# A float32 output projection as two float16 products, with the context's remainder in idle rows

## The chip, the cores and the metric

One core of one Trainium2 chip. The metric is device microseconds of one launch, less is better; the numbers of a profile come from one profiled execution. PE is TensorE's matmuls and PEld its weight loads, DVE is VectorE, ACT ScalarE, POOL GpSimd, SP SyncE (it only issues DMAs here).

## The reference, cut to what matters

An audio tower of two layers over 32 samples, each of 384 tokens after dilation, 192 features wide. Layer 0 has segment attention, a gated linear attention and a mixture of 8 experts. Layer 1 has 12 heads of 16 features over quantised activations, then a GELU feed-forward. The change lies in the last step of layer 1's attention:

```python
logits = jnp.einsum('bhnd,bhmd->bhnm', Q, K)
attn = integer_approx_softmax(logits)
ctx = jnp.einsum('bhnm,bhmd->bhnd', attn, V)
ctx = ctx.transpose(0, 2, 1, 3).reshape(B, N, H * D)
return ctx @ Wo + bo          # H * D = 192 rows of Wo
```

## The kernel before

The kernel goes through four stages, with a barrier between them: a front stage (layer 0's attention and shared feed-forward, to about 1050 us), the routed experts (to about 1432 us), a combining stage, and layer 1 (from about 1600 us to the end). The order of work on each engine is written out by hand; each engine runs its queue in order, and semaphores tie the queues.

Layer 1 runs as a software pipeline. One step(b) per sample has 9 slots `s` (`NS`) of 4 heads `k`. In each quarter slot TensorE issues one transposed score matmul of sample b (`shifted_scores`) and one plain score matmul of sample b+1 (`scores`, for the row maxima); ScalarE turns the first into weights (`weights`, L2089), VectorE takes the maximum of the second (`maxima`, L2197). Both have two PSUM buffers, so TensorE can be two of them ahead. All other work is hung in at chosen places "k == 1" or "k == 3" of a slot: values times weights (`weigh_values`, L1915, after each slot), queries, keys and values of later samples, the output projection of sample f = b-1, its feed-forward (L338), and the second feed-forward product of sample e = b-2 (`ffn_out`, L1946).

The context leaves PSUM in three blocks j = 0, 1, 2 of 4 heads. `weigh_values` writes each head to 32 rows of which 16 are features, one is the sum of the weights and the rest repeat it (the values are stored in 32 columns per head, 16 of them ones). On VectorE `context_inverse` (L2206) transposes a block in 32x32 pieces to `ctt` and takes the reciprocal of the sums, `context` (L2212, L2217) multiplies the 16 features of each head and transposes `ctt` back to `cxT[j]`: 128 rows, 4 heads x (16 features and 16 idle rows), 384 tokens. Blocks 0 and 1 of sample b come in step(b) (slots 3 to 4 and 6 to 7), block 2 in step(b+1) (slots 0 to 1). `project_out` (L1923) multiplies the three blocks with `wo[:, 2:5]`, in which the idle rows are zero: token tiles 0 and 1 in slot 2 behind k = 3, token tile 2 in slot 3 behind k = 1, into the PSUM buffers `Q`. Then `add_attention` (L2224), `norm_statistics`, `deviation` on GpSimd (L1800, L1802), `normalise` (L2241), and in slot 5 the transposes of the normed sample (`norm_transposes`, L1930), which wait for `v1_ready`, the value scaling of the next sample (L2187), because they reuse its PSUM buffer.

GpSimd's queue in a step: `maxima_parts` (L1782 to L1794), `add_bias` (L1764), three `split`s of queries and keys into float16 halves (a cast L1771, a subtraction L1773), `deviation`, `statistics` (L1758), `maxima_parts` of the next sample.

Of the kernel before, what the change touches and what calls it, by code (L numbers as in the profile page):

```python
# [17 lines left out]
P = 128  # L18
# [92 lines left out]
def tower(nc, x, w_a, w_b, we_a, we_b, w_down_e, wq_a, wq_b, w_down0, w_out1, w_o, consts, params, out):  # L111
# [15 lines left out]
    with ctx:  # L127
# [241 lines left out]
        s_const = sig("const_landed", 3 * 16)  # L369
        s_weights = sig("weights_landed", 3 * 16)  # L370
# [3 lines left out]
        s_prep = sig("prepared", 22)  # L374

        with nc.Block() as block:
            @block.sync
            def _(sp):
                sp.dma_start(cst[:], consts).then_inc(s_const.sem, 16)
                sp.dma_start(par[:], params).then_inc(s_const.sem, 16)  # L380
                sp.dma_start(wo[:], w_o).then_inc(s_const.sem, 16)
                sp.wait_ge(s_const.sem, s_const.nth(0))

            @block.vector
            def _(dve):
                dve.wait_ge(s_const.sem, s_const.nth(0))
                nc.vector.tensor_copy(id16[:], ident).then_inc(s_prep.sem, 1)
                nc.vector.tensor_tensor(ahead[:], mask, ident, ALU.subtract).then_inc(s_prep.sem, 1)
                nc.vector.tensor_scalar(neg_bf[:], par[:, V_BF:V_BF + 1], -1.0, None, ALU.mult).then_inc(s_prep.sem, 1)
                nc.vector.tensor_scalar(neg_sg[:], par[:, V_SG:V_SG + 1], -1.0, None, ALU.mult).then_inc(s_prep.sem, 1)  # L390
                nc.vector.tensor_copy(filled[:], cst[:, K_CAP:K_CAP + E0]).then_inc(s_prep.sem, 1)
                nc.vector.memset(absmax[:], 0.0).then_inc(s_prep.sem, 1)
                nc.vector.memset(everyone[:], 1.0).then_inc(s_prep.sem, 1)
                nc.vector.memset(largest[:], 0.0).then_inc(s_prep.sem, 1)
                for p in range(2):
                    nc.vector.tensor_scalar(mark[p][:, :, :, 0], cst[:, K_OWN:K_OWN + 2 * NT].rearrange("p (t i) -> p t i", i=2),
                                            float(2 * N * (p - 2)), None, ALU.add).then_inc(s_prep.sem, 1)
# [3 lines left out]
                last.then_inc(s_prep.sem, 1)  # L401
                nc.vector.memset(nobody[:, :, :, 1], 0.0).then_inc(s_prep.sem, 1)

            @block.gpsimd
            def _(pool):
                for padded in (xs, xsT_b, qd, kd, hnT_b):
                    nc.gpsimd.memset(padded[:], 0.0).then_inc(s_prep.sem, 1)
                nc.gpsimd.memset(ones[:], 1.0).then_inc(s_prep.sem, 1)
                nc.gpsimd.memset(nothing[:], 0.0).then_inc(s_prep.sem, 1)
                nc.gpsimd.memset(neghalf[:], -0.5).then_inc(s_prep.sem, 1)  # L410
                nc.gpsimd.memset(prob[:], 0.0).then_inc(s_prep.sem, 1)
                nc.gpsimd.memset(vals[:, :, D:D + 1], 1.0).then_inc(s_prep.sem, 1)
# [4 lines left out]
        xsTa_ready = sig("xsTa_ready")  # L417
        xsTb_ready = sig("xsTb_ready")
# [8 lines left out]
        ln_stat = [sig(n, 2) for n in ("ln0_stat", "ln1_stat", "ln2_stat")]  # L427
        ln_rstd = [sig(n, 2) for n in ("ln0_rstd", "ln1_rstd", "ln2_rstd")]
# [22 lines left out]
        hnTa_ready = sig("hnTa_ready")  # L451
        hnTb_ready = sig("hnTb_ready")
# [41 lines left out]
        with nc.Block() as block:  # L494
# [86 lines left out]
            def _(pool):  # L581
# [14 lines left out]
                def front_rstd(b, n):  # L596
                    pool.wait_ge(ln_stat[n].sem, ln_stat[n].nth(b))
                    stand(pool)
                    nc.gpsimd.tensor_scalar(vars_[n][:], mvs[n][:, :, 1], 1e-5, None, ALU.add).then_inc(ln_rstd[n].sem, 1)
                    pool.wait_ge(ln_rstd[n].sem, ln_rstd[n].nth(b, 1))  # L600
                    nc.gpsimd.tensor_tensor(rstds[n][:], vars_[n][:], neghalf[:], ALU.pow).then_inc(ln_rstd[n].sem, 1)
# [53 lines left out]
            def _(pe):  # L655
# [18 lines left out]
                def segment_scores(q):  # L674
                    pe.wait_ge(xsTa_ready.sem, xsTa_ready.nth(q))
                    pe.wait_ge(xsTb_ready.sem, xsTb_ready.nth(q))
# [57 lines left out]
                def project_out(l):  # L734
                    pe.wait_ge(hnTa_ready.sem, hnTa_ready.nth(l))
                    pe.wait_ge(hnTb_ready.sem, hnTb_ready.nth(l))
# [110 lines left out]
            def _(act):  # L847
# [5 lines left out]
                def copy_segments(q):  # L853
                    act.wait_ge(xsT_psum.sem, xsT_psum.nth(q, 1))
                    nc.scalar.activation(xsT_a[:], F[0][:, 0:N], ACT.Copy).then_inc(xsTa_ready.sem, 1)
# [45 lines left out]
                def scale_and_shift(l):  # L901
                    act.wait_ge(xnT_psum[1].sem, xnT_psum[1].nth(l, 1))
                    nc.scalar.activation(hnT_a[:], L[0][:, 0:N], ACT.Identity, scale=par[:, V_GA:V_GA + 1],
                                         bias=par[:, V_BA:V_BA + 1]).then_inc(hnTa_ready.sem, 1)
# [59 lines left out]
            def _(dve):  # L964
# [9 lines left out]
                def statistics(b, n, src):  # L974
                    for t in range(NT):
                        last = nc.vector.bn_stats(sts[n][:, t, :], src[:, t, :])
                    last.then_inc(ln_stat[n].sem, 1)

                def aggregate(b, n):
                    dve.wait_ge(ln_stat[n].sem, ln_stat[n].nth(b, 1))  # L980
# [3 lines left out]
                    last.then_inc(ln_stat[n].sem, 1)  # L984

                def normalise(b, n, src, dst):
                    dve.wait_ge(ln_rstd[n].sem, ln_rstd[n].nth(b))
# [12 lines left out]
                def copy_segments(q):  # L1000
                    dve.wait_ge(xsT_psum.sem, xsT_psum.nth(q, 2))
                    nc.vector.tensor_copy(xsT_b[0:HALF], F[1][0:HALF, 0:N]).then_inc(xsTb_ready.sem, 1)
# [67 lines left out]
                def scale_and_shift(l):  # L1070
                    dve.wait_ge(xnT_psum[1].sem, xnT_psum[1].nth(l, 2))
                    nc.vector.tensor_scalar(hnT_b[0:HALF], L[1][0:HALF, 0:N], par[0:HALF, V_GB:V_GB + 1],
                                            par[0:HALF, V_BB:V_BB + 1], ALU.mult, ALU.add).then_inc(hnTb_ready.sem, 1)
# [170 lines left out]
        y_sent = [sig("y_even_sent", 64), sig("y_odd_sent", 64)]  # L1244
        NPAIR = NTILE // 2

        with nc.Block() as block:
# [100 lines left out]
            def _(act):  # L1348
# [16 lines left out]

                silus(0, 0)
# [15 lines left out]
            def _(dve):  # L1382
# [245 lines left out]
        cx_step = sig("cx_step", 2 * NT)  # L1628
        cx_ready = sig("cx_ready", NT)
# [26 lines left out]
        with nc.Block() as block:  # L1656
# [97 lines left out]
            def _(pool):  # L1754
# [48 lines left out]

                def step(b, attn, nxt, n2, n3, f):
# [35 lines left out]
            def _(pe):  # L1840
# [320 lines left out]
            def _(dve):  # L2161
# [48 lines left out]
                def context(b, j, first):  # L2210
# [47 lines left out]
                def step(b, par_, first, attn, nxt, n3, f, e):  # L2258
                    q0, q1 = par_, 1 - par_
                    for s in range(NS):  # L2260
                        for k in range(4):
# [23 lines left out]
                            if k == 3 and s == 4:  # L2285
                                if f is not None:
# [144 lines left out]
```

## Time and profile before

| what | value |
|---|---|
| median of 3 runs | 2884.92 us (2884.64 to 2887.78) |
| profiled execution, its own time | 2884.62 us |
| its span, first to last instruction | 2882.8 us |
| mean granted TensorE clock | 0.941 |
| PE busy | 2490.1 us, 86% |
| DVE busy | 2036.1 us, 71% |
| ACT busy | 1406.9 us, 49% |
| POOL busy | 1222.2 us, 42% |

The shares are means over stages with different limits. In the slices of the page that belong to layer 1 PE shows nine tenths, DVE eight, ACT six and POOL two. A PE record is as long as one matmul from its start to its modelled end, and neighbours overlap: what a row of matmuls costs is read from its start times, not from the mean duration. The chain of waits goes back from a last instruction to whatever released it, and counts each stretch of time once.

### The profile page before, as it was taken

The numbers are of one execution on the slowest core, as the hardware profiler recorded it, in microseconds if no ns is written. First come the engines' busy times: TensorE is split into PE (matmuls) and PEld (weight loads), VectorE is DVE, ScalarE is ACT, GpSimd is POOL, SyncE is SP. The second block draws the span as 40 slices with busy tenths as digits, with TensorE's granted clock in tenths as the row PEclk, the third lists the DMA queues.
The fourth block names the chain that finished last, engine by engine and source line by source line (L and its number), as shares of the span: only waits on it lengthen the run. The fifth ranks groups of instructions, "written<-read, shape, count | busy, mean of one in ns | idle before, by whom it ended". The sixth has DMA issues, their size and how long they took to land. (4 is left out here: it accounts for less than half of the span.)

```text
span 2882.8 us, 61511 instructions
## 1 busy us (share of the span) xinstructions
PE 2490.1 (86%) x17032; PEld 1620.7 (56%) x17033; DVE 2036.1 (71%) x5676; ACT 1406.9 (49%) x2863; POOL 1222.2 (42%) x1873
## 2 busy tenths in 40 slices
PE   4699999999999958999700289999999999999998
PEld 3578888878888735767500025554444444554545
DVE  4678888888888733333278478888888888888873
ACT  3334444444444313444323066666666666666664
POOL 1356666566666634666667222222222222222210
PEclk9799999999999979999855589999999999999999
DMA  3233232322323224555388222222222222222210
GB/s 123 76 118 88 72 88 70 82 82 74 89 71 89 68 84 121 135 132 138 99 266 258 62 64 76 73 68 74 75 75 71 72 70 71 73 73 71 75 47 18
DMA packets 338909, 261.61 MB, mean 91 GB/s; under 512 B 166848, under 2 KB 300000, under 8 KB 338720
## 3 DMA queue, kind: packets, MB, share of 16 engines
q1 hardware_dynamic: 312736, 219.75, 28.6%
q0 software_dynamic: 26112, 41.13, 4.4%
q8 instruction: 28, 0.46, 0.1%
q14 instruction: 33, 0.27, 0.0%
HBM read 105.46 MB, written 123.83 MB: 80 GB/s over the span
## 5 line engine op out<-in xcount | busy, mean ns | idle before, releaser
L2089 ACT ACTIVATE big<-ps,cst 128x384 int32<-128x384 f32 x1152 | 603.6, 577 | 265.7 <-PE ps L1901 263.3
L2197 DVE TENSOR_REDUCE negmax<-ps 128x1 f32<-128x384 f32 x1152 | 582.4, 547 | 123.7 <-PE ps L1879 119.9
L338 PE MATMUL ps<-ffx,wa_hi 128*128 128x384 f16 x1152 | 377.2, 328 | 8.2 <-DVE h L1152 5.9
L1782 POOL TENSOR_SCALAR nmf<-negmax 128x24 f32<-128x24 f32 x64 | 17.0, 266 | 579.1 <-DVE negmax L2197 579.1
L1915 PE MATMUL ps<-big 128*32 128x384 f32 x2304 | 246.4, 500 | 0.4 <-ACT big L2089 0.4
L918 ACT ACTIVATE silu<-ps 128x384 f32<-128x384 f32 x192 | 94.3, 491 | 252.8 <-PE ps L338 252.5
L782 PE MATMUL ps<-wdown,gu 128*128 128x192 f32 x1152 | 203.7, 328 | 1.8 <-DVE pos_odd L1123 1.1
L1441 DVE TENSOR_TENSOR gu<-ps,stacks 128x512 f32<-128x512 f32 x56 | 58.8, 1051 | 199.3 <-PE ps L1319 199.3
L338 PEld LDWEIGHTS ps<-ffx,wa_hi 128*128 128x128 f16 x1152 | 112.3, 97 | 145.8 <-issue 81.0
L782 PEld LDWEIGHTS ps<-wdown,gu 128*128 128x128 f32 x1152 | 189.8, 191 | 2.4 <-issue 1.2
L338 PE MATMUL ps<-ffx,wb_lo 128*128 128x384 f16 x576 | 188.2, 327 | 0.0
L338 PE MATMUL ps<-ffx,wb_hi 128*128 128x384 f16 x576 | 188.1, 326 | 0.0
L338 PE MATMUL ps<-ffx,wa_lo 128*128 128x384 f16 x576 | 187.9, 326 | 0.0
L1879 PE MATMUL ps<-stacks 48*128 48x384 f16 x576 | 166.4, 342 | 20.0 <-DMA stacks<-parts_scratch 13.4
L1845 PE MATMUL ps<-id,qnat 128*128 128x128 f16 x192 | 17.2, 229 | 183.0 <-DVE qnat L2181 182.7
L1901 PE MATMUL ps<-stacks 64*128 64x384 f16 x576 | 158.9, 331 | 17.4 <-ACT big L2089 12.2
L1901 PE MATMUL ps<-gu 64*128 64x384 f16 x576 | 157.3, 331 | 14.6 <-ACT big L2089 13.8
L1879 PE MATMUL ps<-gu 48*128 48x384 f16 x576 | 160.3, 332 | 0.6 <-DVE negmax L2197 0.6
L1331 PE MATMUL ps<-wdown_e,gu 128*128 x896 | 154.9, 326 | 2.4 <-issue 2.4
L1331 PEld LDWEIGHTS ps<-wdown_e,gu 128*128 128x128 f32 x896 | 148.6, 190 | 10.6 <-issue 2.7
L1298 POOL DMA_INDIRECT routed_y_scratch<-hid,owner_even x112 | 108.4, 968 | 62.9 <-issue 27.5
L1144 DVE TENSOR_TENSOR gu<-ps,silu 128x384 f32<-128x384 f32 x192 | 106.3, 553 | 40.3 <-ACT silu L918 26.7
(350 smaller groups left out, 6222.8 us busy)
## 6 DMA issues: line engine op xcount, KB each, us to landing
big<-routed_y_scratch SPq DMA_DIRECT2D x32, 576.0 KB, 4.9
h_scratch<-h SPq DMA_DIRECT2D x48, 288.0 KB, 4.4
h2r<-h_scratch SPq DMA_DIRECT2D x32, 288.0 KB, 4.2
base_scratch<-h SPq DMA_DIRECT2D x32, 288.0 KB
big<-base_scratch SPq DMA_DIRECT2D x32, 288.0 KB, 3.0
h_even<-h_scratch SPq DMA_DIRECT2D x32, 288.0 KB, 2.8
parts_scratch<-decay SPq DMA_DIRECT2D x96, 96.0 KB, 1.7
parts_scratch<-qk_min SPq DMA_DIRECT2D x192, 48.0 KB, 2.0
```

The lines of the kernel that those rows point to most:

```text
L338: last = nc.tensor.matmul(out_, w, a, start=i == 0, stop=i == len(terms) - 1)
L782: last = nc.tensor.matmul(D3[:, t, 0:D], gu[:, j, cols(t)], wdown0[:, j, :], start=j == 0, stop=j == HS0 - 1)
L918: nc.scalar.activation(silu[:, i % 2, :], G[i % 2][:, 0:N], ACT.Silu).then_inc(silu_ready.sem, 1)
L1144: nc.vector.tensor_tensor(gu[:, i, :], U[i % 2][:, 0:N], silu[:, i % 2, :], ALU.mult).then_inc(hid_ready.sem, 1)
L1298: nc.gpsimd.indirect_dma_start(yt_dram[:, :], to, y_tile[p][:, c, :], None).then_inc(y_sent[p].sem, 16)
L1331: last = nc.tensor.matmul(Y4[:, t, 0:D], h_tile[p][j][:, cols(t)], wdown_e[:, bass.ds(e + j, 1), :], start=j == 0, stop=j == 1)
L1441: nc.vector.tensor_tensor(fourth(h_tile[p][0]), by_token(UT[p]), by_token(s_tile[p][0]), ALU.mult).then_inc(hid1_ready.sem, 1)
L1879: nc.tensor.matmul(S[n % 2], st_[r, h // 2, cols(s % NT)], st_[r, NG + h // 2, :], start=True, stop=True).then_inc(s_psum.sem, 1)
L1901: nc.tensor.matmul(T[n % 2], st_[r, NG + h // 2, cols(s % NT)], st_[r, h // 2, :], start=True, stop=True).then_inc(sT_psum.sem, 1)
L1915: last = nc.tensor.matmul(ct[k * 32:k * 32 + 32], v1[par_][m][:, at:at + 2 * DH], pT[(4 * s + k) % 12].bitcast(F32), start=m == 0, stop=m ...
L2089: nc.scalar.activation(pT[n % 12], T[n % 2], ACT.Relu, scale=LOG2E * BITS, bias=cst[:, K_QSC:K_QSC + 1]).then_inc(p_ready.sem, 1)
L2197: nc.vector.tensor_reduce(negmax[:, s % NT, h % 2, h // 2:h // 2 + 1], S[n % 2], AX.X, ALU.max, negate=True).then_inc(max_ready.sem, 1)
```

## The change

It does five things.

1. The context is split into two float16 halves before the second transpose. On GpSimd `split_context` casts the 16 features of each head to `cx16[:, :, 0:16]` and writes the remainder (value minus cast) to `cx16[:, :, 16:32]`, the places that become the idle rows. It comes three times per sample and stands in GpSimd's queue behind the first `split` (j = 2 of sample f), behind `deviation` (j = 0) and at the end (j = 1).
2. `context` ends with the multiplication; the transpose, now of `cx16` in float16, is `turn_context`, which waits for the halves. In VectorE's queue it stands, for j = 2, in slot 2 behind k = 1 (before: slot 1, k = 1); for j = 0 in slot 4, k = 3 ahead of `normalise` (before: slot 4, k = 1); for j = 1 in slot 7, k = 3 (before: slot 7, k = 1).
3. `w_o` on the host gets each head's 16 rows twice, so that main part and remainder meet the same weights.
4. The weights are split once, in the expert stage: `wo_hi` by ScalarE at its start, `wo_lo` by VectorE at its end, both in tiles `xh` of the front stage. `project_out` multiplies each block with `wo_hi` and with `wo_lo`.
5. Pairs of semaphores are merged (`s_prep` into `passed`, `xsTa`/`xsTb`, `hnTa`/`hnTb`, `ln_stat`/`ln_rstd`, constants and weights), with each wait raised to the common count.

```diff
-        cxT = [xsT_a[:], xsT_b[:], probT[:].rearrange("p t n -> p (t n)")]
+        cxT = [w.bitcast(F16)[:, 0:N] for w in (xsT_a[:], xsT_b[:], probT[:].rearrange("p t n -> p (t n)"))]
+        cx16 = sb("cx16", [P, NH, 2 * DH], F16)
+        wo_hi, wo_lo = xh[0], xh[1]
...
+                nc.scalar.activation(wo_hi[:, :, 0:D], wo[:, 2:5, :], ACT.Copy).then_inc(wo_split.sem, 1)
                 silus(0, 0)
...
+                dve.wait_ge(wo_split.sem, wo_split.nth(0, 1))
+                nc.vector.tensor_tensor(wo_lo[:, :, 0:D], wo[:, 2:5, :], wo_hi[:, :, 0:D], ALU.subtract).then_inc(wo_split.sem, 1)
...
+                def split_context(b, j):
+                    pool.wait_ge(cx_step.sem, cx_step.nth(b, 2 * j + 2))
+                    c32 = ctt[:].rearrange("p (c i) -> p c i", i=2 * DH)[:, :, 0:DH]
+                    stand(pool)
+                    nc.gpsimd.tensor_copy(cx16[:, :, 0:DH], c32).then_inc(cx_split.sem, 1)
+                    pool.wait_ge(cx_split.sem, cx_split.nth(b, 2 * j + 1))
+                    nc.gpsimd.tensor_tensor(cx16[:, :, DH:2 * DH], c32, cx16[:, :, 0:DH], ALU.subtract).then_inc(cx_split.sem, 1)
+
                 def step(b, attn, nxt, n2, n3, f):
...
                     if n2:
-                        for i in range(3):
+                        split(b + 2, 0)
+                    if f is not None:
+                        split_context(f, 2)
+                    if n2:
+                        for i in range(1, 3):
                             split(b + 2, i)
                     if f is not None:
                         deviation(f)
+                    if attn:
+                        split_context(b, 0)
                     if n3:
                         statistics(b + 3)
                     if nxt:
                         maxima_parts(b + 1, 0)
+                    if attn:
+                        split_context(b, 1)
...
                     for t in range(first, end):
+                        o = Q[q][:, (t - first) * D:(t - first + 1) * D]
                         for j in range(NT):
-                            last = nc.tensor.matmul(Q[q][:, (t - first) * D:(t - first + 1) * D], cxT[j][:, cols(t)],
-                                                    wo[:, 2 + j, :], start=j == 0, stop=j == NT - 1)
+                            nc.tensor.matmul(o, cxT[j][:, cols(t)], wo_hi[:, j, 0:D], start=j == 0, stop=False)
+                            last = nc.tensor.matmul(o, cxT[j][:, cols(t)], wo_lo[:, j, 0:D], start=False, stop=j == NT - 1)
                     last.then_inc(wo1_psum.sem, 1)
...
                                             ALU.mult).then_inc(cx_step.sem, 1)
-                    dve.wait_ge(cx_step.sem, cx_step.nth(b, 2 * j + 2))
+
+                def turn_context(b, j, first):
+                    dve.wait_ge(cx_split.sem, cx_split.nth(b, 2 * j + 2))
                     if j == 0 and not first:
                         dve.wait_ge(wo1_psum.sem, wo1_psum.nth(b - 1))
-                    nc.vector.transpose(cxT[j], ctt[:]).then_inc(cx_ready.sem, 1)
+                    nc.vector.transpose(cxT[j], cx16[:].rearrange("p c i -> p (c i)")).then_inc(cx_ready.sem, 1)
...
+                            if k == 1 and s == 2 and f is not None:
+                                turn_context(f, 2, False)
...
                             if k == 3 and s == 4:
+                                if attn:
+                                    turn_context(b, 0, first)
                                 if f is not None:
                                     normalise(f, 1 - par_)
...
+                            if k == 3 and s == 7 and attn:
+                                turn_context(b, 1, first)
                             if k == 3 and s == 7 and n3:
                                 quantise(b + 3, 2)
...
-        w_o[:, 2 + j].reshape(4, 2, DH, D)[:, 0] = f(L1_attn_Wo)[j * HALF:(j + 1) * HALF].reshape(4, DH, D)
+        w_o[:, 2 + j].reshape(4, 2, DH, D)[:] = f(L1_attn_Wo)[j * HALF:(j + 1) * HALF].reshape(4, 1, DH, D)
```

## Rows read from the trace of the kernel before

**Rows 1.** Table by stretch: stretch, length, busy us per engine, clock, DMA share, GB/s.

```profile
2185.21:2222.68 37.47, 36.28 (x269) 18.69 (x265) 30.40 (x74) 25.28 (x51) 9.28 (x22) 1.00 0.27 72
2198.79:2207.29 8.50, 8.50 (x66) 5.39 (x63) 8.24 (x26) 3.94 (x8) 1.39 (x4) 1.00 0.00 1
```

**Rows 2.** Chain of waits: start, length, what, records; two pieces and the last sample's.

```profile
2194.21 2.15 PE ps L1923 x12
2197.58 1.17 PE ps L1923 x6
...
2854.76 3.19 PE ps L1923 x18
```

**Rows 3.** Order of time, even step, slot 2: start, length, engine, line, operation.

```profile
2192.80 1.01 DVE L2197 TENSOR_REDUCE negmax<-ps 128x1 f32<-128x384 f32 x2
...
2194.09 1.02 DVE L2197 TENSOR_REDUCE negmax<-ps 128x1 f32<-128x384 f32 x2 [0.28 <-PE ps L1879]
2194.14 0.59 PE L1923 MATMUL ps<-wo,xsT_a 128*128 128x192 f32 x2
```

**Rows 4.** Order of time, PE: float16 products of the value projection, then a score.

```profile
2202.54 0.26 PE L1862 MATMUL ps<-qa_hi,qT 128*128 128x192 f16 x1
...
2202.96 0.25 PE L1864 MATMUL ps<-qb_hl,qT 128*128 128x192 f16 x1
2203.14 0.33 PE L1901 MATMUL ps<-stacks 64*128 64x384 f16 x1
```

**Rows 5.** One line's instructions, L2217: ns min/median/max, first and last start.

```profile
L2217 DVE STREAM_TRANSPOSE xsT_a<-qd x32: 578/579/580, 1682.1 to 2833.7; 128x384 f32<-128x384 f32 x32
```

**Rows 6.** Order of time, DVE: a two-input operation of 384 elements.

```profile
2196.49 0.56 DVE L2224 TENSOR_TENSOR xs<-ps,h 128x384 f32<-128x384 f32 x1 [1.38 <-PE ps L1923]
```

**Rows 7.** Order of time, odd step, slot 2: second maximum and projection.

```profile
2230.14 1.02 DVE L2197 TENSOR_REDUCE negmax<-ps 128x1 f32<-128x384 f32 x2
...
2231.64 0.59 PE L1923 MATMUL ps<-wo,xsT_a 128*128 128x192 f32 x2
```

**Rows 8.** Order of time, POOL's casts and subtractions, and the context's multiplication.

```profile
2184.53 0.20 POOL L1786 CAST nm_b<-nmf 128x12 f16<-128x12 f32 x1 [0.17 <-POOL nmf L1782]
2184.81 0.22 POOL L1788 TENSOR_TENSOR nmr<-nmf,nm_b 128x12 f32<-128x12 f32 x1
...
2188.32 0.51 POOL L1771 CAST decay<-silu 128x384 f16<-128x384 f32 x1 [1.25 <-ACT silu L2080]
2188.64 0.39 DVE L2212 TENSOR_TENSOR qd<-qd,sinv 128x192 f32<-128x192 f32 x1
...
2188.91 0.91 POOL L1773 TENSOR_TENSOR decay<-silu,decay 128x384 f16<-128x384 f32 x1
```

**Rows 9.** Order of time, even step, slots 4 and 5: DVE ahead of the norm transposes.

```profile
2203.26 0.35 DVE L2212 TENSOR_TENSOR qd<-qd,sinv 128x192 f32<-128x192 f32 x1
...
2204.76 1.01 DVE L2197 TENSOR_REDUCE negmax<-ps 128x1 f32<-128x384 f32 x2
...
2206.82 0.41 DVE L2187 SCALAR_TENSOR_TENSOR big<-ps,qscale,par 128x192 f32<-128x192 f32 x1
...
2207.29 0.55 PE L1930 MATMUL ps<-cst,xn 128*128 128x128 f32 x3
```

**Rows 10.** Order of time, DVE, even step, slot 8: behind the quantising steps.

```profile
2220.27 1.02 DVE L2197 TENSOR_REDUCE negmax<-ps 128x1 f32<-128x384 f32 x2 [0.50 <-PE ps L1879]
```

**Rows 11.** Order of time, expert stage: ACT's first silu, DVE's and POOL's last.

```profile
1093.02 0.60 ACT L1353 ACTIVATE stacks<-ps 128x512 f32<-128x512 f32 x1 [35.43 <-PE ps L1319]
...
1415.44 1.06 DVE L1443 TENSOR_TENSOR gu<-ps,stacks 64x512 f32<-64x512 f32 x1 [0.61 <-ACT stacks L1355]
...
1431.07 0.96 POOL L1298 DMA_INDIRECT routed_y_scratch<-att,owner_odd  x1 [0.30 <-issue]
```

**Rows 12.** Order of time, the step without maxima: a POOL addition beside DVE.

```profile
2819.93 1.41 POOL L1764 TENSOR_TENSOR h<-h,par 128x576 f32<-128x576 f32 x1
...
2820.57 0.99 DVE L2212 TENSOR_TENSOR qd<-qd,sinv 128x192 f32<-128x192 f32 x1
```

More of the change, by code:

```diff
@@ L367, in staged @@
             return at[:, k * wide:k * wide + chunks[n][k][1].shape[1]]
-        s_const = sig("const_landed", 3 * 16)
-        s_weights = sig("weights_landed", 3 * 16)
+        s_const = sig("weights_landed", 3 * 16)
+        s_weights = Signal(s_const.sem, 3 * 16, 3 * 16)
         s_stage = [sig("staged_even", 32), sig("staged_odd", 32)]
@@ L386, in _ @@
                 dve.wait_ge(s_const.sem, s_const.nth(0))
[L387 to L394, printed above, removed]
+                nc.vector.tensor_copy(id16[:], ident).then_inc(passed, 1)
+                nc.vector.tensor_tensor(ahead[:], mask, ident, ALU.subtract).then_inc(passed, 1)
+                nc.vector.tensor_scalar(neg_bf[:], par[:, V_BF:V_BF + 1], -1.0, None, ALU.mult).then_inc(passed, 1)
+                nc.vector.tensor_scalar(neg_sg[:], par[:, V_SG:V_SG + 1], -1.0, None, ALU.mult).then_inc(passed, 1)
+                nc.vector.tensor_copy(filled[:], cst[:, K_CAP:K_CAP + E0]).then_inc(passed, 1)
+                nc.vector.memset(absmax[:], 0.0).then_inc(passed, 1)
+                nc.vector.memset(everyone[:], 1.0).then_inc(passed, 1)
+                nc.vector.memset(largest[:], 0.0).then_inc(passed, 1)
                 for p in range(2):
                     nc.vector.tensor_scalar(mark[p][:, :, :, 0], cst[:, K_OWN:K_OWN + 2 * NT].rearrange("p (t i) -> p t i", i=2),
-                                            float(2 * N * (p - 2)), None, ALU.add).then_inc(s_prep.sem, 1)
+                                            float(2 * N * (p - 2)), None, ALU.add).then_inc(passed, 1)
                 for e in range(2 * E0):
@@ L400, in _ @@
                                                    None, ALU.add)
-                last.then_inc(s_prep.sem, 1)
-                nc.vector.memset(nobody[:, :, :, 1], 0.0).then_inc(s_prep.sem, 1)
+                last.then_inc(passed, 1)
+                nc.vector.memset(nobody[:, :, :, 1], 0.0).then_inc(passed, 1)
             @block.gpsimd
@@ L406, in _ @@
                 for padded in (xs, xsT_b, qd, kd, hnT_b):
[L407 to L412, printed above, removed]
+                    nc.gpsimd.memset(padded[:], 0.0).then_inc(passed, 1)
+                nc.gpsimd.memset(ones[:], 1.0).then_inc(passed, 1)
+                nc.gpsimd.memset(nothing[:], 0.0).then_inc(passed, 1)
+                nc.gpsimd.memset(neghalf[:], -0.5).then_inc(passed, 1)
+                nc.gpsimd.memset(prob[:], 0.0).then_inc(passed, 1)
+                nc.gpsimd.memset(vals[:, :, D:D + 1], 1.0).then_inc(passed, 1)
         x_landed = sig("x_landed", 32)
         xsT_psum = sig("xsT_psum", 2)
-        xsTa_ready = sig("xsTa_ready")
-        xsTb_ready = sig("xsTb_ready")
+        xsT_ready = sig("xsT_ready", 2)
         scores0 = sig("scores0")
@@ L426, in tower @@
         h1_ready = sig("h1_ready")
-        ln_stat = [sig(n, 2) for n in ("ln0_stat", "ln1_stat", "ln2_stat")]
-        ln_rstd = [sig(n, 2) for n in ("ln0_rstd", "ln1_rstd", "ln2_rstd")]
+        ln_step = [sig(n, 4) for n in ("ln0_step", "ln1_step", "ln2_step")]
         xn_ready = [sig(n) for n in ("xn0_ready", "xn1_ready", "xn2_ready")]
@@ L450, in tower @@
         hn_step = sig("hn_step", 3)
-        hnTa_ready = sig("hnTa_ready")
-        hnTb_ready = sig("hnTb_ready")
+        hnT_ready = sig("hnT_ready", 2)
         wo_psum = sig("wo_psum")
@@ L596, in front_rstd @@
                 def front_rstd(b, n):
-                    pool.wait_ge(ln_stat[n].sem, ln_stat[n].nth(b))
+                    pool.wait_ge(ln_step[n].sem, ln_step[n].nth(b, 2))
                     stand(pool)
-                    nc.gpsimd.tensor_scalar(vars_[n][:], mvs[n][:, :, 1], 1e-5, None, ALU.add).then_inc(ln_rstd[n].sem, 1)
-                    pool.wait_ge(ln_rstd[n].sem, ln_rstd[n].nth(b, 1))
-                    nc.gpsimd.tensor_tensor(rstds[n][:], vars_[n][:], neghalf[:], ALU.pow).then_inc(ln_rstd[n].sem, 1)
+                    nc.gpsimd.tensor_scalar(vars_[n][:], mvs[n][:, :, 1], 1e-5, None, ALU.add).then_inc(ln_step[n].sem, 1)
+                    pool.wait_ge(ln_step[n].sem, ln_step[n].nth(b, 3))
+                    nc.gpsimd.tensor_tensor(rstds[n][:], vars_[n][:], neghalf[:], ALU.pow).then_inc(ln_step[n].sem, 1)
                 def scatter(b, p):
@@ L674, in segment_scores @@
                 def segment_scores(q):
-                    pe.wait_ge(xsTa_ready.sem, xsTa_ready.nth(q))
-                    pe.wait_ge(xsTb_ready.sem, xsTb_ready.nth(q))
+                    pe.wait_ge(xsT_ready.sem, xsT_ready.nth(q))
                     for t in range(NT):
@@ L734, in project_out @@
                 def project_out(l):
-                    pe.wait_ge(hnTa_ready.sem, hnTa_ready.nth(l))
-                    pe.wait_ge(hnTb_ready.sem, hnTb_ready.nth(l))
+                    pe.wait_ge(hnT_ready.sem, hnT_ready.nth(l))
                     for t in range(NT):
@@ L976, in statistics @@
                         last = nc.vector.bn_stats(sts[n][:, t, :], src[:, t, :])
-                    last.then_inc(ln_stat[n].sem, 1)
+                    last.then_inc(ln_step[n].sem, 1)
                 def aggregate(b, n):
-                    dve.wait_ge(ln_stat[n].sem, ln_stat[n].nth(b, 1))
+                    dve.wait_ge(ln_step[n].sem, ln_step[n].nth(b, 1))
                     stand(dve)
@@ L983, in aggregate @@
                         last = nc.vector.bn_aggr(mvs[n][:, t, :], sts[n][:, t, :])
-                    last.then_inc(ln_stat[n].sem, 1)
+                    last.then_inc(ln_step[n].sem, 1)
                 def normalise(b, n, src, dst):
-                    dve.wait_ge(ln_rstd[n].sem, ln_rstd[n].nth(b))
+                    dve.wait_ge(ln_step[n].sem, ln_step[n].nth(b))
                     for t in range(NT):
@@ L1244, in tower @@
         y_sent = [sig("y_even_sent", 64), sig("y_odd_sent", 64)]
+        wo_split = sig("wo_split", 2)
         NPAIR = NTILE // 2
@@ L1628, in tower @@
         cx_step = sig("cx_step", 2 * NT)
+        cx_split = sig("cx_split", 2 * NT)
         cx_ready = sig("cx_ready", NT)
```

9 lines of the change are left out of this document (4 added, 5 removed).

## The prediction

> **What bounds the kernel now.** I went from the stretch to the instruction. The table by stretch takes one whole step of the second layer's loop (one sample's attention, with the next samples' preparation interleaved): in 37.47 us TensorE is busy 36.28, VectorE 30.40, ScalarE 25.28 and GpSimd 9.28 [rows 1]. A busy TensorE need not be the bound, since matmul records overlap, so the chain of waits comes next: there the output projection stands with its whole length, 2.15 us for the piece of two token tiles and 1.17 us for the piece of one [rows 2]. The loop repeats exactly: the larger piece starts at 2194.14 and then at 2231.64, 37.50 us apart [rows 3, 7]. Last I read the order of time around both pieces, for who is free beside them. The second line of the table by stretch warns of a rival bound: from 2198.79 to 2207.29, behind the smaller piece, VectorE is busy 8.24 of 8.50 us [rows 1]. What TensorE gains counts only if VectorE can start that stretch earlier too and gets nothing more to do in it.
>
> **TensorE: 9 float32 products become 18 float16 products.** A float32 product of 192 columns is two records: the pieces are 12 and 6 records long for 6 and 3 products [rows 2]. In the larger one they advance by 2.15/12 = 0.18 us, gaps at its two ends included. The count of records stays 18; what changes is their spacing. The trace has float16 products of the very shape of the new ones, 128x192 with a 128x128 stationary, in the value projection: six start from 2202.54 to 2202.96, 0.42/5 = 0.084 us apart, and the next score matmul starts at 2203.14, so a piece of six takes 0.60 us [rows 4]. Twelve take 0.60 + 6 x 0.084 = 1.10. The pieces shrink by 2.15 - 1.10 = 1.05 and 1.17 - 0.60 = 0.57, together 1.62 us per sample. All of it is on the chain. The clock is granted in full in this step (1.00) [rows 1], the higher of its two levels, and TensorE stays as dense as before around the pieces; I cost it at nothing.
>
> **VectorE: the transpose moves, same count.** context() loses its 32x32 transpose and turn_context() has it, two to four half-slots later, now from float16. In float32 it takes 578 ns [rows 5]. No row has a 16-bit one. For the lower bound, two elements at a time: a two-input operation of 384 elements takes 0.56 us [rows 6], one of 192 takes 0.35 [rows 9], so 192 element times less are worth 0.2, which gives 378. The other end is a slowdown by as much, 778; but nothing in the rows makes smaller elements dearer. I take 578, the same instruction on the same number of elements (at 778 the stalls grow by 0.2 and the stretch behind by another 0.2, 12 us in all: 2854). The Trainium skill has both answers: its Vector Engine (DVE) Microarchitecture Reference, section 3.8, lets the transpose array sustain one element per cycle per lane, while VectorE: DVE Perf Modes, "What auto-detection actually checks", takes the packed two-element mode if every tensor is 16-bit. No row here decides between them; by the first the sum below stands, by the second the first rival comes.
>
> **Where it moves to, c = 2.** The turn now stands right ahead of the third pair of maxima in slot 2, and the projection waits for it. In the even step the second maximum ends at 2193.81, VectorE then sat idle until 2194.09, and the projection started at 2194.14. The transpose would run 2193.84 to 2194.42, and with 0.06 to the matmul TensorE starts at 2194.48: a new stall of 0.34. In the odd step the maximum ends at 2231.16, the turn at 2231.77, TensorE starts at 2231.83 against 2231.64: 0.19 [rows 3, 7]. Queued behind the turn are the two maxima of that slot, 0.3 later; they end (2195.4) before the shorter piece does (2195.6), so nothing else is late. The float16 halves are ready: GpSimd is free at 2189.82, context() ended at 2189.03, the pair takes about 1 us (below), and so they are there nearly 3 us before the turn [rows 8].
>
> **GpSimd: two operations three times per step.** Bounds: 12 elements take 0.20 (cast) and 0.22 (subtract), 384 take 0.51 and 0.91 [rows 8]. By the slope 192 take 0.35 and 0.55; with 0.08 between and 0.19 to begin, 1.2 us after context(). GpSimd has 28 us idle per step [rows 1]; the two later splits of queries and keys move by about 0.7 to 1 us, and with them their stores on SP and the row store behind these, whose landing the scores want only from slot 6 on: nothing. c = 0 is the tight place: context() ends at 2203.61, the halves are ready at about 2204.8. The maxima ahead of the turn end at 2205.77, 0.58 sooner once the transpose ahead of them is gone, 2205.2: 0.4 us are left. There the turn stands ahead of normalise() instead of behind context(): same sum of work by the next wait, the last value scaling at 2207.23, for which TensorE's 2207.29 waits with no slack [rows 9]. So this costs 0, up to 0.05. c = 1: the turn now stands one pair of maxima later, together with the third quantising step, so two pairs of maxima come up to 0.58 later; ahead of 2220.27 VectorE sat idle 0.50, so at most 0.1 gets past that point, and the score matmuls run two maxima ahead: nothing [rows 10].
>
> **The rest.** The split of the weights is one ScalarE copy and one VectorE subtraction of 576 elements in the expert stage. ScalarE idles 35.43 us ahead of its first silu there, and VectorE's last product ends at 1416.5 while GpSimd's scatters go on to 1432.0 [rows 11]: 0; a microsecond if that cover were gone. The merged semaphores keep each wait's condition. The duplicated rows of w_o change no size.
>
> **The sum.** 30 samples in steps that pair even and odd: 15 x (2 x 1.62 - 0.34 - 0.19) = 15 x 2.71 = 40.7. In the step without maxima VectorE is free and the full 1.62 comes. The last sample's 18 records (3.19 on the chain [rows 2]) shrink to 1.60, but GpSimd's 1.2 us now lie in the open: 0.5 net. Together 42.8. From the profiled execution's own 2884.6 us (its span is 2882.8; the median of the three runs, 2884.9, is 0.3 from it) that gives 2842 us. Its own range, with up to 0.15 per step either way, is 2838 to 2847.
>
> **Rivals.** (1) The 16-bit transpose takes 378 ns. The stalls fall to 0.14 and 0: 15 x 3.10 + 1.6 + 0.7 = 48.8, so 2836. For it: two 2-byte operands. Against: nothing in the rows. (2) VectorE gives part back between 2198.79 and 2207.29, where it has 0.26 us idle and TensorE waits for its end. What does it: GpSimd's new reads beside a VectorE operation. A two-input one from SBUF took 0.99 instead of 0.35, while a GpSimd addition ran from 2819.93 to 2821.34 [rows 9, 12]: 0.65 lost. Against it: beside the new pair at c = 0 VectorE reads scores and values from PSUM. At 0.65 a step: 30 x (1.355 - 0.65) + 2.1 = 23.3, so 2861. The rule in the Trainium skill, SBUF — State Buffer, section "SBUF: two separate sides", that this shared port pair is an exclusive lock held for the whole instruction, agrees with the 0.99; it speaks against this change, as its GpSimd work is new, though by it too the PSUM readers go free. (3) Slower: two float16 products with the same stationary do not pack, each taking as long as a float32 record, 0.18. Then the pieces keep their length and the stalls remain: 15 x 0.53 = +8, so 2893. It decides from a spacing of 0.084 + 1.355/18 = 0.159. Against: six real products at 0.084, with no worse spaced though each has its own stationary [rows 4]. (4) The saving is absorbed by a wait I have not seen, and nothing is left: 2885.
>
> **Chances.** Forecast 0.60; (1) 0.18; (2) 0.15; (3) 0.04; (4) 0.03. A measurement of this kernel tells about 0.2%, 6 us, from no change: faster by more is the forecast, (1) and (2), 0.93; within it 0.03; slower 0.04. The range takes in (1) and (2) with their spread: 2832 to 2864; only (3) and (4) and some tails are out.
>
> **What would show it.** The projection as 18 float16 records of 192 columns per step, 0.084 apart, its pieces near 1.1 and 0.6 us; TensorE idle 0.2 to 0.35 us ahead of the larger piece, released by the turn's transpose; that transpose at 578 (or 378) ns; a step of 36.1 to 36.2 us instead of 37.5; VectorE's share up, with the same work in less time. Wrong: VectorE's turn idle on a GpSimd wait at c = 0, or a two-input VectorE operation stretched in every step, or TensorE waiting longer at 2207.29's matmul.

## The result, and the profile of the changed kernel

The changed kernel takes 2874.8 us (median of seven runs, 2867.0 to 2883.7), the kernel before on the same chip 2885.5 us (seven runs). The ratio is 0.9964, with a 95% interval of 0.9952 to 0.9975. It is faster, but by 10.6 us and not by 42.8: a quarter of the forecast gain came, and the time lies outside the range. The profiled execution took 2874.73 us, its span is 2872.9.

The page of the changed kernel, its lines on busy time, instruction queues, the chain's shares and VectorE's maxima:

```profile
span 2872.9 us, 61983 instructions
...
PE 2457.7 (86%) x17032; PEld 1571.2 (55%) x17033; DVE 2026.1 (71%) x5677; ACT 1410.4 (49%) x2864; POOL 1300.9 (45%) x2065
...
q14 instruction: 93, 0.76, 0.1%
...
PE 36%; issue 3%; DVE 3%; ACT 2%; DMA 0%; SPq 0%; POOL 0%; DVEq 0%; POOLq 0%; ACTq 0%
...
L2215 DVE TENSOR_REDUCE negmax<-ps 128x1 f32<-128x384 f32 x1152 | 582.1, 547 | 178.5 <-PE ps L1896 131.0
```

The same lines of the kernel before:

```profile
span 2882.8 us, 61511 instructions
...
q14 instruction: 33, 0.27, 0.0%
...
PE 39%; ACT 2%; DVE 2%; issue 1%; DMA 0%; SPq 0%; POOL 0%; POOLq 0%; DVEq 0%; ACTq 0%
...
L2197 DVE TENSOR_REDUCE negmax<-ps 128x1 f32<-128x384 f32 x1152 | 582.4, 547 | 123.7 <-PE ps L1879 119.9
```

Three things to see. The maxima cost the same 582 us, but the idle time ahead of them grew by 55 us while the part that waits for TensorE grew only by 11. The chain holds 3% of "issue", time in which an engine waits for nothing that the profile shows, where it held 1%. And queue 14, which carries instructions, moved 93 packets instead of 33.

The table by stretch for three steps in a row (columns as in [rows 1]) says that this is not spread evenly:

```profile
1992.43:2028.34 35.91, 34.68 (x265) 16.97 (x263) 29.00 (x72) 25.24 (x51) 11.75 (x28) 1.00 0.28 75
2028.34:2069.16 40.82, 37.72 (x266) 17.64 (x267) 31.11 (x76) 25.62 (x51) 11.87 (x28) 0.92 0.25 67
2069.16:2105.06 35.90, 34.67 (x265) 16.97 (x262) 28.99 (x72) 25.25 (x51) 11.74 (x28) 1.00 0.29 76
```

The first and the third are below the forecast step of 36.1 to 36.2. Only the one between is long, with the same instructions in it, and so it is every second step: twelve of them take 37.8 to 40.8 us, eleven of these over 39. The loop's body holds two steps, so the long one comes once per pass. The first steps (35.9, 36.1, 35.9, up to 1804 us) and the last are not long: no jump back lies in them.

The chain of waits of the changed kernel around one jump (start, length, what; "DVEq" is VectorE's sequencer, L2362 the condition of the loop), and VectorE's waits between 2000 and 2700 us (us in total, times, longest):

```profile
2025.86 0.19 DVE negmax L2215
2026.06 3.94 issue
2030.00 0.06 DVEq L2362
...
2030.73 0.50 PE ps L1896
```

```profile
DVE negmax L2215 <- PE ps L1896: 54.3, 77, 2.0
DVE negmax L2215 <- issue: 31.9, 9, 3.7
```

The chain has nothing but "issue" from 2026.06, while VectorE's sequencer is at the loop's condition, to 2030.00. Nothing that it waits for is shown. The maximum that was still running ends at 2026.41, and VectorE's next starts at 2030.12, 3.71 us idle (order of time):

```profile
2025.39 1.02 DVE L2215 TENSOR_REDUCE negmax<-ps 128x1 f32<-128x384 f32 x2
2030.12 2.17 DVE L2215 TENSOR_REDUCE negmax<-ps 128x1 f32<-128x384 f32 x4 [3.71 <-issue]
```

In the kernel before the waits view of the same stretch has no such line for VectorE. The packets of queue 14 lie at these jumps: the view of DMA has two of them from 2026.06 to 2030.00, inside the gap, and five in all up to 2101.30, just before the next jump. Between 1850 and 2650 us the changed kernel has 54, the kernel before none.

```profile
q14 instruction: 2, 0.02, 1.9%
q14 instruction: 5, 0.04, 0.2%
q14 instruction: 54, 0.44, 0.2%
```

What follows the stall is a second loss, in the table by stretch of the changed kernel:

```profile
2026.42:2030.12 3.70, 2.15 (x19) 0.80 (x19) 0.00 (x1) 2.89 (x6) 2.44 (x6) 1.00 0.35 84
2030.73:2039.60 8.87, 8.87 (x40) 3.62 (x41) 4.46 (x10) 4.48 (x8) 4.59 (x8) 0.62 0.22 67
2039.60:2048.00 8.40, 8.17 (x74) 4.84 (x77) 7.22 (x20) 4.92 (x10) 1.62 (x3) 1.00 0.26 72
```

TensorE runs out of work (2.15 us busy of 3.70), and behind that its granted clock has a mean of 0.62 for 8.87 us, much of it at the lower of its two levels: the 384-column product takes 0.50 us there (the last line of the chain above) and 0.33 elsewhere. This is the worst of the twelve jumps. In the step behind the first jump the clock stays at 1.00, and in ten others its mean is 0.96:

```profile
1804.17:1842.01 37.84, 34.94 (x266) 17.40 (x267) 30.95 (x76) 25.50 (x50) 11.87 (x28) 1.00 0.27 73
2105.06:2144.56 39.50, 36.47 (x266) 17.51 (x267) 30.95 (x76) 25.50 (x51) 11.99 (x28) 0.96 0.26 69
```

The steps' own terms stand in the trace as the prediction put them (one line's instructions, ns min/median/max, as in [rows 5], of the changed kernel):

```profile
L1941 PE MATMUL ps<-xh_even,xsT_a x96: 242/246/257, 1704.1 to 2847.0; 128*128 128x192 f16 x96
L2237 DVE STREAM_TRANSPOSE probT<-cx x32: 567/569/578, 1703.3 to 2845.3; 128x384 f16<-128x384 f16 x32
L1809 POOL CAST cx<-qd x96: 335/343/347, 1679.4 to 2844.3; 128x192 f16<-128x192 f32 x96
L1811 POOL TENSOR_TENSOR cx<-qd,cx x96: 543/547/552, 1679.9 to 2844.7; 128x192 f16<-128x192 f32 x96
```

### The profile page after: what moved, and what is told of

It reads as the page before. It is cut to its first block and busy times, and to the rows that moved or that the text cites. A ratio compares the mean times of both kernels' runs of the same rounds, so it can differ in the third digit from the quotient of the medians.

```text
span 2872.9 us, 61983 instructions
## 1 busy us (share of the span) xinstructions
PE 2457.7 (86%) x17032; PEld 1571.2 (55%) x17033; DVE 2026.1 (71%) x5677; ACT 1410.4 (49%) x2864; POOL 1300.9 (45%) x2065
## 5 line engine op out<-in xcount | busy, mean ns | idle before, releaser
L1932 PE MATMUL ps<-big 128*32 128x384 f32 x2304 | 253.8, 513 | 0.4 <-ACT big L2107 0.4
L1328 PEld LDWEIGHTS ps<-wdown_e,gu 128*128 128x128 f32 x896 | 148.6, 190 | 10.6 <-issue 2.7
```

The lines of the kernel that those rows point to most:

```text
L1328: last = nc.tensor.matmul(Y4[:, t, 0:D], h_tile[p][j][:, cols(t)], wdown_e[:, bass.ds(e + j, 1), :], start=j == 0, stop=j == 1)
L1932: last = nc.tensor.matmul(ct[k * 32:k * 32 + 32], v1[par_][m][:, at:at + 2 * DH], pT[(4 * s + k) % 12].bitcast(F32), start=m == 0, stop=m ...
```

## The experiments

Two theories on the long steps. **A, the place of the code:** the loop's body has 276 instructions of VectorE in both kernels, but in VectorE's stream (all its instructions in the order of the built program, counted from 0) it begins at instruction 1305 before and at 1313 after. Seven of the eight come from the merged layer-norm semaphores, which make the compiler put seven more address computations into the first layer's loop (277 before, 284 after); one is the subtraction that makes wo_lo. At some places each jump back has to fetch code again. **B, the work in the loop:** the new split, the turn or its semaphores stall VectorE. A can be tried without touching the loop: each of the kernels with "pad" has so many one-column writes of VectorE to a tile that nobody reads, ahead of the second layer.

**24 instructions more, changed kernel (after_pad24).**

```
                 nc.vector.tensor_tensor(wo_lo[:, :, 0:D], wo[:, 2:5, :], wo_hi[:, :, 0:D], ALU.subtract).then_inc(wo_split.sem, 1)
+                for i in range(24):
+                    nc.vector.memset(spare[:, i:i + 1], 0.0)
```

> The changed kernel with 24 one-element memsets more on VectorE at the end of the expert stage, where VectorE is idle. Nothing in the loop of layer 1 is touched; its 276 VectorE instructions only stand 24 further back in VectorE's stream. Theory A (place: the 3.3 to 3.7 us in which VectorE waits at every jump back of its loop come from refetching instructions, because the same loop body now lies differently over the blocks in which instructions are fetched): no such gap, queue 14 back to some 33 to 46 packets, every step near 35.9 us, and 12 gaps of about 3.45 us less than the changed kernel: 2875 - 41 = 2834 us, 2828 to 2842. Theory B (work: the gap comes from what the change does in the loop, the turn, the new waits or GpSimd's splits): same gaps, 2875 us, 2868 to 2882.

Measured: 2839.1 us (2836.1 to 2840.7), ratio to the kernel before 0.9834 [0.9818, 0.9850]. Its page:

```profile
span 2838.9 us, 62007 instructions
...
q14 instruction: 33, 0.27, 0.0%
```

Twenty-four instructions more make the changed kernel some 36 us faster. Every pair of steps takes 35.9 and 36.1 us. B alone can't do that.

**8 instructions more, kernel before (before_pad8),** the same edit with 8, behind the last product of the expert stage.

> The kernel before with 8 one-element memsets more on VectorE at the end of the expert stage; its layer-1 loop then begins at the place in VectorE's stream at which the changed kernel's begins (8 instructions further than before). Theory A (place): a gap of 3.3 to 3.8 us at each of the 12 jumps back, 60 more packets on queue 14, steps of 37.5 and about 41 us: 2885 + 41 = 2926 us, 2915 to 2935. Theory B (work): no gap, 2885 us.

Measured: 2918.2 us (2917.6 to 2921.9), ratio 1.0116 [1.0099, 1.0133]: slower by 1.2%, by eight writes of one column. Page and waits view (2000 to 2700 us):

```profile
span 2915.7 us, 61519 instructions
...
q14 instruction: 93, 0.76, 0.1%
```

```profile
DVE negmax L2200 <- issue: 31.1, 9, 3.7
```

Stall and packets are those of the changed kernel (31.9 us in 9, 93 packets), in a kernel that has nothing of the change. B has fallen. The loss of 31.6 us is a little below what I expected.

**32 instructions more, kernel before (before_pad32),** the control for the added writes themselves.

> Control: the kernel before with 32 memsets more at the same place. Theory A (place): 32 instructions put the loop at the place of the changed kernel with 24 more; if that place is good there, it is good here: no gap, no more packets on queue 14, 2885 us, 2881 to 2890. If the memsets themselves cost time (a rival to A for the run with 8), this one costs four times what that one does.

Measured: 2883.7 us (2879.1 to 2886.8), ratio 0.9992 [0.9982, 1.0002], 33 packets, steps of 37.45 and 37.53 us. Neither the writes nor the tile that they go to (the same in both kernels) cost anything; the place does.

**One merge undone (after_unmerged).** The changed kernel with separate semaphores for the layer norms' statistics and rstd, as before; the other merges stay. The loop begins at instruction 1306.

```
-        ln_step = [sig(n, 4) for n in ("ln0_step", "ln1_step", "ln2_step")]
+        ln_stat = [sig(n, 2) for n in ("ln0_stat", "ln1_stat", "ln2_stat")]
+        ln_rstd = [sig(n, 2) for n in ("ln0_rstd", "ln1_rstd", "ln2_rstd")]
...
-                    dve.wait_ge(ln_step[n].sem, ln_step[n].nth(b))
+                    dve.wait_ge(ln_rstd[n].sem, ln_rstd[n].nth(b))
```

> The changed kernel with one part undone: the layer norms of the front stage have their two semaphores each again (as before). That takes 7 address computations out of VectorE's front loop, so the layer-1 loop begins 7 instructions earlier than in the changed kernel, one later than before. Theory A (place): the gap goes away if one instruction's shift keeps the loop clear of the next block: 2834 us, 2828 to 2842; if the boundary lies right behind the place of before, the gap stays and it is 2875. Theory B (work): 2875 us. A gain from the front stage itself (7 instructions less in 14 passes) is below 1 us.

Measured: 2837.5 us (2836.2 to 2838.1), ratio 0.9831 [0.9815, 0.9848]. Two steps in a row:

```profile
2165.84:2201.90 36.06, 34.62 (x266) 17.11 (x264) 29.99 (x74) 25.20 (x50) 11.70 (x28) 1.00 0.27 75
2201.90:2237.80 35.90, 34.67 (x266) 16.99 (x266) 30.00 (x74) 25.25 (x51) 11.77 (x28) 1.00 0.28 76
```

Without this merge the change is worth 49 us. The merge, an edit far from the float16 split that I had costed at nothing, takes 37 of them back.

**Where the bad places lie (before_pad136, before_pad264, before_pad20, before_pad27).** The same edit with 136, 264, 20 and 27 writes; one run each.

> The kernel before with 136 one-column memsets of VectorE (128 more than before_pad8) at the end of the expert stage; they cost about 128 x 0.06 us = 8 us themselves unless they lie beside a wait. It asks what the period of the bad places is. If code comes in blocks of 128 instructions (8192-byte packets of 64-byte instructions), this place is as bad as that of before_pad8: 3.3 to 3.8 us per jump back, 93 packets on queue 14, 2918 to 2935 us. If it comes in blocks of 256: 33 packets, steps of 37.5 us, 2885 to 2897 us.

> The kernel before with 264 one-column memsets of VectorE (256 more than before_pad8). Bad by either block size if the place within a block is what decides: about 93 packets on queue 14, steps with 39 to 41 us every second time, 2925 to 2945 us. If it is good (2890 to 2905 us), the absolute place or something else decides and the theory of the loop's place is not complete.

> The kernel before with 20 one-column memsets of VectorE at the end of the expert stage: its second-layer loop of 276 instructions starts at instruction 1325 of VectorE's stream. Theory A with blocks of 128 instructions: 276 instructions touch three blocks at most places and four where the loop's start falls into the last 19 of 128; the bad place 1313 and the good ones 1306 and 1337 leave room for a bad stretch that begins at 1307 to 1313 and ends at 1325 to 1331. So this start must be bad: 93 to 95 packets on queue 14, stalls of 3.3 to 3.8 us per jump back, 2918 to 2930 us. If the stretch is not that of a fourth block (only 1313 and its like are bad), it is good: 33 packets, 2880 to 2890 us.

> The same with 27 memsets: the loop starts at instruction 1332, just behind the last place that the theory of the fourth block allows to be bad (1331). Theory A: good, 33 packets on queue 14, no stall of VectorE, 2880 to 2890 us. If the bad stretch is wider than a fourth block can make it (up to 1336): 93 to 95 packets and 2918 to 2930 us.

Measured, with the starts of the loop in VectorE's stream and their remainder by 128:

| kernel | start | by 128 | us | packets on queue 14 | stalls |
|---|---|---|---|---|---|
| before | 1305 | 25 | 2885 | 33 | none |
| after_unmerged | 1306 | 26 | 2837 | 33 | none |
| before_pad8 | 1313 | 33 | 2918 | 93 | 3.3 to 3.7 us |
| before_pad20 | 1325 | 45 | 2914 | 93 | 2.3 to 2.6 us, then 0.7 to 0.9 |
| before_pad27 | 1332 | 52 | 2885 | 33 | none |
| before_pad32, after_pad24 | 1337 | 57 | 2884, 2839 | 33 | none |
| before_pad136 | 1441 | 33 | 2926 | 94 | 3.4 to 3.8 us |
| before_pad264 | 1569 | 33 | 2926 | 95 | 3.4 to 3.7 us |

The page of before_pad136:

```profile
q14 instruction: 94, 0.77, 0.1%
```

The places 1313, 1441 and 1569, 128 apart, are all bad, which blocks of 128 instructions allow and blocks of 256 do not; 0.76 MB in 93 packets are 8.2 KB each. 276 = 2 x 128 + 20, so the body touches three blocks of 128 at most places and four where it starts in the last 19 of a block. The bad starts then are 19 in a row, beginning at remainder 27 to 33; both edges that this foretold held (1325 bad, 1332 good). By this count the blocks begin at a remainder of 46 to 52 and not at 0; why, no run shows. The five added packets per jump back (60 in 12) fit four blocks and the one behind them; that last count is argued, not tried. before_pad20 came in below its expectation (2914 for 2918 or more): its first stall is a microsecond shorter, with a second, short one 2 us behind it. before_pad136 and before_pad264 take 8 us more than before_pad8; whether that is their added writes, one run of each can't tell.

**The turn one place earlier (unmerged_early_turn).** What is left of the change's price. In after_unmerged, order of time, VectorE's second maximum and turn, then TensorE's projection:

```profile
2172.84 1.01 DVE L2216 TENSOR_REDUCE negmax<-ps 128x1 f32<-128x384 f32 x2
2173.77 0.57 DVE L2238 STREAM_TRANSPOSE probT<-cx 128x384 f16<-128x384 f16 x1
```

```profile
2174.48 0.24 PE L1942 MATMUL ps<-xh_even,xsT_a 128*128 128x192 f16 x1 [0.23 <-DVE probT L2238]
```

```
-                            if k == 1 and s == 2 and f is not None:
-                                turn_context(f, 2, False)
+                            if k == 3 and s == 1 and f is not None:
+                                turn_context(f, 2, False)
                             if k == 3 and s == 1 and e is not None:
                                 add_ffn(e, par_, 0, q0)
```

> The kernel of after_unmerged with one move: VectorE turns the last third of the context (turn_context(f, 2)) one place earlier, ahead of the output addition add_ffn(e, 0), and no longer behind the next 512-column maximum. Theory A (the only cost left of the chain through GpSimd and VectorE is that TensorE waits for this turn at the head of the output projection, 7.8 us in 30 waits of the trace of the changed kernel): the wait goes and the kernel takes 2829 to 2834 us instead of 2837.5. Theory C (the turn waits at its earlier place for GpSimd's subtraction and holds VectorE, so that the maxima slip instead): 2837 to 2845.

(The 7.8 us named there add TensorE's matmul and weight-load rows; the matmuls alone waited 4.4 us in 16 times.) Measured: 2833.5 us (2832.6 to 2836.4, five runs), ratio 0.9821 [0.9808, 0.9835]. By its ratio this is not told apart from after_unmerged (0.9831 [0.9815, 0.9848]); the steps tell it. The same place in its trace, VectorE then TensorE:

```profile
2173.19 1.01 DVE L2216 TENSOR_REDUCE negmax<-ps 128x1 f32<-128x384 f32 x2
2174.49 1.02 DVE L2216 TENSOR_REDUCE negmax<-ps 128x1 f32<-128x384 f32 x2 [0.28 <-PE ps L1897]
```

```profile
2174.54 0.26 PE L1942 MATMUL ps<-xh_even,xsT_a 128*128 128x192 f16 x1
```

TensorE no longer waits, VectorE has its 0.28 us of idle back as before the change [rows 3], and a pair of steps takes 71.70 us instead of 72.00: 15 x 0.30 = 4.5, with 3.9 between the medians. Of the kernels that compute everything this one has the lowest median.

**Half of the products left out (unmerged_hi_only).** The kernel leaves out the products with the low part of the weights. It tells whether the projection's time still sets the step.

```
-                            nc.tensor.matmul(o, cxT[j][:, cols(t)], wo_hi[:, j, 0:D], start=j == 0, stop=False)
-                            last = nc.tensor.matmul(o, cxT[j][:, cols(t)], wo_lo[:, j, 0:D], start=False, stop=j == NT - 1)
+                            last = nc.tensor.matmul(o, cxT[j][:, cols(t)], wo_hi[:, j, 0:D], start=j == 0, stop=j == NT - 1)
```

> The kernel of after_unmerged with nine products instead of eighteen in each output projection: those with wo_lo are left out, so the low part of the weights is not computed. Nine products at the 0.083 us of the float16 rows are 0.75 us per sample. If all of the projection lies on the chain that sets the step (TensorE binds): 16 x 0.75 = 12.0 us less than after_unmerged, 2824 to 2828. If VectorE has become the bound, or nearly so: 2832 to 2838, and the waits of VectorE for TensorE at its maxima vanish.

That text has a slip of mine: there are 32 samples, not 16, so nine products less are 32 x 0.75 = 24 us if all of them lie on the chain. Measured: 2818.3 us (2816.1 to 2820.5), ratio 0.9766 [0.9752, 0.9781], so 19.1 less than after_unmerged; a pair of steps takes 70.93 us instead of 72.00, 1.07 of the 1.50 taken out. Neither reading on record fits: TensorE is the bound for most of it. Its chain of waits at the head of the projection, in an even step and in the odd one behind it:

```profile
2166.58 0.55 DVE negmax L2215
2167.12 0.49 DVE probT L2237
2167.75 0.66 PE ps L1942 x6
...
2202.98 0.08 PE ps L1897
2203.06 0.66 PE ps L1942 x6
```

In the odd step the turn is not on the chain, and in the even one TensorE waits for it 0.23 us, as in after_unmerged; so the turn does not take the missing 0.43. Most of it goes behind the larger piece. From the first score matmul there to the products of values and weights after_unmerged takes 0.43 us (2175.56 to 2175.99), this kernel 0.57 in the even step and 0.70 in the odd one (order of time, TensorE), 0.41 more together. A weight load of TensorE waits for ScalarE's weights in it, so a part of this is ScalarE's; whether VectorE's maxima behind the turn have a share, no run tells apart.

```profile
2203.66 0.33 PE L1919 MATMUL ps<-gu 64*128 64x384 f16 x1
2204.01 0.09 PEld L1919 LDWEIGHTS ps<-gu 64*128 64x128 f16 x1 [0.27 <-ACT big L2107]
2204.36 0.85 PE L1933 MATMUL ps<-big 128*32 128x384 f32 x8
```

## Why the prediction was wrong, step by step

**The step that failed: "The rest".** "The merged semaphores keep each wait's condition" is so, and says nothing of cost. The step never asked where the edits put the loop in VectorE's instructions, nor whether the loop is fetched anew at each jump. Without that place the kernel takes 2837.2 us in its profiled execution, 47.4 less than before. At its place the twelve long steps sum to 472.4 us, 39.2 more than twelve clean ones of 36.10; the profiled executions differ by 37.5. That is the term put at nothing. The deviation of 32 us is this term, less the 4.6 us by which the forecast gain was too small (below). That the time still came out below the kernel before is the gain of the split, less this loss; no rival of the prediction stood for it.

What a jump costs: VectorE idle for 3.3 to 3.7 us (42.5 in 12 in the waits view), a TensorE wait of 2.0 us in the mean behind it, and in eleven of twelve then a stretch with a lower granted clock. The long steps last 1.7 to 4.7 us more than 36.10, 3.3 in the mean (39.2 / 12): 1.7 where the clock stayed at 1.00, 3.1 to 3.5 with a mean of 0.96 in the step, 4.7 with 0.92.

The Trainium skill bears on it: Advanced Engine Details and Errata, section "ISA Cache", states 32 KB for an engine other than TensorE, held as two cache lines of 16 KB with 256 instructions each, and configurable per engine. With the 32 KB the runs agree as far as the count of five packets goes: three blocks of 8.2 KB and the one behind them would fit, and no packet comes; four and the one behind them would not. They differ on the line: the packets are of 8.2 KB, and with lines of 256 instructions the starts 1313 and 1441, 128 apart, could not both be bad for a body of 276. The Trainium skill's CRC Debugging, section "Comparing the Two Runs", names queue 14 as that of the sequencers' instruction refills; the packets at the jumps agree.

**TensorE's pieces: right.** Forecast 1.10 and 0.60. In after_unmerged the piece of twelve starts at 2174.48 and the next score at 2175.56, 1.08, and the piece of six takes 0.60 (2176.78 to 2177.38); the products are 0.083 apart.

```profile
2175.56 0.33 PE L1919 MATMUL ps<-stacks 64*128 64x384 f16 x1
```

Rival 3 (float16 products that don't pack, 2893) is out.

**The transpose: right at 578.** Its medians are 567 to 571 ns in the changed kernel and its longest 579. Rival 1 (378 ns, 2836) is out, though its time comes close to the clean kernel's by another way. Of the two statements of the Trainium skill that were weighed, that of its Vector Engine (DVE) Microarchitecture Reference, section 3.8, one element per cycle and lane, is the one that this 16-bit transpose bears out.

**The stall on the turn: right in mechanism, too large.** Even step: forecast 0.34, the trace has 0.23. Odd step: forecast 0.19, no idle time is booked there (the turn ends at 2210.33, TensorE starts at 2210.38):

```profile
2209.76 0.57 DVE L2238 STREAM_TRANSPOSE probT<-cx 128x384 f16<-128x384 f16 x1
2210.38 0.26 PE L1942 MATMUL ps<-xh_even,xsT_a 128*128 128x192 f16 x1
```

I had taken the old distance between the second maximum and the projection; in the new steps the maximum comes a little earlier against TensorE's work. Why, no run tells apart. The pair of steps came out at 72.00 against the 74.99 before: 2.99 instead of 2.71, 15 x 0.28 = 4.2 of the 4.6 us by which the clean kernel beats the forecast of 42.8 (of its 47.4 us, 1.9 lie ahead of the second layer's steps, which begin at 1604.4 against 1606.3 us; over all these kernels that start lies anywhere from 1603 to 1608). The early turn, 0.30 per pair, agrees with the size.

**GpSimd and rival 2: the cost is nothing, as forecast.** Cast and subtraction take 0.34 and 0.55 (forecast 0.35 and 0.55). VectorE's turn waited for the subtraction three times in the whole kernel, 2.6 us in all, never at c = 0 inside the loop; the two long waits (1.2 us each) are in the last sample, where the sum had put GpSimd's 1.2 us in the open. (3.19 - 1.60 - 1.2 is 0.4 there, not 0.5.) GpSimd works 11.7 us per step instead of 9.28, and the two-input operation that rival 2 would have stretched is as long as before, its longest too (first the kernel before, then the changed one):

```profile
L2212 DVE TENSOR_TENSOR qd<-qd,sinv x96: 342/348/995, 1681.8 to 2853.2; 128x192 f32<-128x192 f32 x96
```

```profile
L2230 DVE TENSOR_TENSOR qd<-qd,sinv x96: 347/349/987, 1678.9 to 2843.7; 128x192 f32<-128x192 f32 x96
```

VectorE is busy 30.00 us of a clean step against 30.40 before [rows 1]; rival 2 (2861) did not take place.

**The slower side.** I gave a loss 0.04, and to a wait that I had not seen 0.03. An unseen wait is what came, though it took three quarters of the saving and not all of it, and eight instructions at the same place make the unchanged kernel 1.2% slower. A range built from the steps' terms alone could not hold this.

## What to carry to other kernels

An edit that computes nothing still moves every later instruction of its engine. Where a loop is about as long as what the engine holds of its code, that alone was worth more than a per cent here: count the body's instructions on each engine and where it starts, and before a small change is judged, look for "issue" idle time just behind the loop's branch and for added packets on queue 14. If they are there, shift the loop by a few cheap instructions and measure the change again.

A step moved onto a waiting path is best put where its engine is idle anyway: here one place earlier, ahead of the maximum that it otherwise delays.

## What the hardware showed that I had not expected

- A loop of 276 VectorE instructions is fetched anew at each jump back from starts 1313, 1325, 1441 and 1569, in 5 packets of 8.2 KB per pass, with a gap of 2.3 to 3.8 us; from 1305, 1306, 1332 and 1337 nothing is fetched in it. Blocks of 128, four touched or three, fit all eight.
- A gap of 3.5 to 3.7 us on VectorE cost 1.7 us where TensorE's granted clock stayed at 1.00 behind it, and 4.7 where it had a mean of 0.62 for 8.9 us.
- A 16-bit transpose of 128x384 takes 567 to 571 ns where the 32-bit one takes 579: next to nothing is gained by the smaller type.
